# Layer three of a graph network: products with its weights stored in stage two, masks as stationary weights in stage three

### What does this kernel compute?

```python
def sage_conv(h, Wl, b, Wr):
    agg = segment_sum(h[src], dst, N) * inv_deg       # mean over neighbours
    return agg @ Wl.T + b + h @ Wr.T
h = relu(layernorm(x))
h = leaky_relu(sage_conv(h, Wl1, bl1, Wr1), 0.01)     # layer one
for i in range(2):                                    # layers two and three
    h = leaky_relu(sage_conv(h, Wlh[i], blh[i], Wrh[i]), 0.01)
x = x + h
h = relu(layernorm(x)) @ W                            # one head of attention
e = leaky_relu((h @ att_src)[src] + (h @ att_dst)[dst], 0.2)
out = x + segment_softmax_sum(e, h[src], dst) + bias
```

### What does the change do?

- Layer three's weights are applied in stage two, before the sum over neighbours. Where stage two transposed its new tile (two 128x128 transposes with the identity), it now multiplies it with both weight matrices of layer three (two matmuls of 256 columns), into three banks. The left half of the product goes to the table that stage three gathers; VectorE adds the bias to the right half, multiplies by the node's degree and adds the left half (`weigh`), and this is stored in `turned`.
- Stage three starts its bank with the stored tile (identity as the stationary weights) and adds the neighbours by four matmuls with masks as the stationary weights and the gathered rows moving. The result has nodes on the partitions and is deg times the layer's output. VectorE then applies the leaky step, multiplies by the inverse degree (one number per partition) and adds x in one operation for each half. The addition of the own tile, the multiplication with the spread inverse degrees, their load, and the dense matmuls with the bias are gone from stage three.
- Degrees by node come from four transposes between the stages.
- In stage three a tile's nodes are no longer paired on a partition: x is loaded, and `tab` (from stage two) and `tab_c` are stored, in pieces of one row (512 and 528 bytes) and no longer of two. `x1_d` is stored in pairs as before and read in pairs by the fourth stage, which read it row by row. Its buffers become a ring of four, x is loaded earlier, and the steps between engines are fewer.

```diff
+        w_out = sage[:, 6656:8448].rearrange("p (v j d) -> p v j d", v=OWN, j=2)
-        x1b = sage[:, 5376:5888].rearrange("p (b j d) -> p b j d", b=2, j=2)
+        x1b = sage[:, 1792:2816].rearrange("p (r j d) -> p r j d", r=RING, j=2)
...
-        ps_zz = [None, bank[3:5], bank[3:6], bank[3:5]]
+        ps_zz = [None, bank[3:5], bank[3:5]]
+        ps_p = bank[5:8]
+        ps_y = bank[0:4]
+        ps_g = bank[4:6]
...
+        def of_node(a, t):
+            u, q = t // 2, t % 2
+            return [a[:, 2 * q + j, u:u + 1] for j in range(2)]
...
-                    eng.dma_start(xin[:, s.r, :, :], pair_rows(x, s.t)).then_inc(ld, 16)
+                    eng.dma_start(xin[:, s.r, :, :], node_rows(x, s.t)).then_inc(ld, 16)
...
-                    wait(eng, S["t_v"], kept(ph, g.t, RING))
-                    eng.dma_start(inv_b[:, g.r, :], inv_d[g.t, :].partition_broadcast(P)
-                                  ).then_inc(S[f"il{g.r}"], 16)
+                    if ph < LAYERS:
+                        wait(eng, S["t_v"], kept(ph, g.t, RING))
+                        eng.dma_start(inv_b[:, g.r, :], inv_d[g.t, :].partition_broadcast(P)
+                                      ).then_inc(S[f"il{g.r}"], 16)
+                    else:
+                        wait(eng, S["x1_v"], g.t - RING + 1)
+                        load_x(g)
...
-                    eng.dma_start(x1c[:, g.n, :, :], node_rows(x1_d, g.t)).then_inc(S[f"cx{g.n}"], 16)
+                    eng.dma_start(x1c[:, g.n, :, :], pair_rows(x1_d, g.t)).then_inc(S[f"cx{g.n}"], 16)
...
+                to = pair_rows(tab[1], o.t) if ph == 1 else node_rows(tab[0], o.t)
...
-                    eng.dma_start(pair_rows(tab_c, o.t), g_c[:, o.r, :, :]).then_inc(S[f"st{o.r}"], 16)
+                    eng.dma_start(node_rows(tab_c, o.t), g_c[:, o.r, :, :]).then_inc(S[f"st{o.r}"], 16)
...
+                        else:
+                            wait(eng, S["w_v"], o.t - len(ps_p) + 1)
+                            for j in range(2):
+                                m = eng.matmul(ps_p[o.t % len(ps_p)][:, j * TILE:(j + 1) * TILE],
+                                               new_t[:, o.v, j * P:(j + 1) * P],
+                                               wcat[:, LAYERS - 1, :], start=True, stop=True)
...
-                    sums(s, LAYERS)
-                o = s.at(-3)
-                if o.there:
-                    own_there(eng, o, LAYERS)
-                    eng.wait_ge(S["t_v"], ka + o.t + 1)
-                    eng.wait_ge(S["z_a"], kept(LAYERS, o.t, 2))
-                    to = ps_zz[LAYERS][o.b]
-                    eng.matmul(to[:, 0:TILE], ones_b[0:SP, :], b_row[:, :, :].rearrange("p j d -> p (j d)"),
-                               start=True, stop=False)
+                    own_there(eng, s, LAYERS)
+                    wait(eng, S["z_a"], kept(LAYERS, s.t, len(ps_y)))
+                    to = ps_y[s.t % len(ps_y)]
+                    eng.matmul(to[:, 0:TILE], ident[:, :], own_t[:, s.v, :], start=True, stop=False)
+                    eng.wait_ge(S["mask_done"], ka + s.t + 1)
+                    rows_there(eng, s, LAYERS)
                     for j in range(2):
-                        of_j = to[:, j * D:(j + 1) * D]
-                        eng.matmul(of_j, own_t[:, o.v, :].rearrange("p (n j) -> p j n", j=2)[:, j, :],
-                                   wcat[:, LAYERS - 1, D:2 * D], start=False, stop=False)
-                        m = eng.matmul(of_j, agg_t[:, o.r, :].rearrange("p (n j) -> p j n", j=2)[:, j, :],
-                                       wcat[:, LAYERS - 1, 0:D], start=False, stop=(j == 1))
-                    m.then_inc(S["dense_done"], 1)
-                o = s.at(-7)
+                        for n in range(2):
+                            m = eng.matmul(to[:, j * D:(j + 1) * D], mask[:, s.mw[j + n], (1 - n) * P:(2 - n) * P],
+                                           rows[:, s.win[j + n], 0:D], start=False, stop=(j == 1 and n == 1))
+                    m.then_inc(S["agg_done"], 1)
+                o = s.at(-4)
...
+            def weigh(f):
+                eng.wait_ge(S["n_cp"], NG + f.t + 1)
+                eng.tensor_tensor(t_b[:, f.b, :, :], pair(ps_p[f.t % len(ps_p)], D, TILE, D),
+                                  b_bc[:, LAYERS - 1, :].unsqueeze(1).to_broadcast([P, 2, D]), ALU.add
+                                  ).then_inc(S["b_v"], 1)
+                eng.wait_ge(S["b_v"], f.t + 1)
+                wait(eng, S[f"sq{f.v}"], 16 * (NG // OWN + f.uses(OWN)))
+                for j, n in enumerate(of_node(deg_n, f.t)):
+                    m = eng.scalar_tensor_tensor(w_out[:, f.v, j, :], t_b[:, f.b, j, :], n, new_h[:, f.r, j, :],
+                                                 ALU.mult, ALU.add)
+                m.then_inc(S["w_v"], 1)
...
+                    f = s.at(-9)
+                    if ph > 1 and f.there:
+                        weigh(f)
...
-                if o.there:
-                    with_own(o, LAYERS)
...
-                    eng.tensor_tensor(x1[:, f.r, :, :], act[:, f.b, :, :], xin[:, f.r, :, :], ALU.add
-                                      ).then_inc(S["x1_v"], 1)
...
-                if o.there:
-                    mean(o, LAYERS)
+                    for j, n in enumerate(of_node(inv_n, f.t)):
+                        m = eng.scalar_tensor_tensor(x1[:, f.r, j, :], act[:, f.b, j, :], n, xin[:, f.r, j, :],
+                                                     ALU.mult, ALU.add)
+                    m.then_inc(S["x1_v"], 1)
...
-            steps(eng, 6, phase_3)
+            steps(eng, 3, phase_3)
```

More of the change, by code:

```diff
@@ L302, in build @@
         mv = sb("mv", [P, 2, GJ, 2])
+        t_b = sb("t_b", [P, 2, 2, D])
+        deg_n = sb("deg_n", [P, 4, HALF])
+        inv_n = sb("inv_n", [P, 4, HALF])
         std = sb("std", [P, 2, GJ])
@@ L365, in build, with pair @@
         ps_o = bank[4:8]
-        def pair(bk, w=D, stride=D):
-            return bk[:, 0:2 * stride].rearrange("p (j w) -> p j w", j=2)[:, :, 0:w]
+        def pair(bk, w=D, stride=D, at=0):
+            return bk[:, 0:2 * stride].rearrange("p (j w) -> p j w", j=2)[:, :, at:at + w]
         names = ("const_g const_v prep_v prep_ld nat_ld src_ld nxt_ld wt_ld row_ld run_ld "
@@ L384, in build @@
         main = [f"{n}{k}" for n, ring in (("ol", OWN), ("sq", OWN), ("il", RING), ("cl", RING)) for k in range(ring)]
+        general += ["ge_v", "ge_a", "ge_m", "gn_v", "gn_a", "gn_m"]
+        main += ["stx2", "stx3", "dn_v", "y_v", "w_v", "dn_ps"]
         S.update((n, S[of]) for n, of in zip(general, main, strict=True))
@@ L502, in phase @@
                         eng.wait_ge(S["deg_v"], 1)
-                        eng.dma_start(inv_d[:, :].rearrange("(u q) e -> u (q e)", q=2),
-                                      deg[:, :, :].rearrange("u q e -> u (q e)")).then_inc(S["inv_st"], 16)
+                        eng.dma_start(inv_d[:, :].rearrange("(u q) e -> u q e", q=2), in_tile[:, :, 0:TILE]
+                                      ).then_inc(S["inv_st"], 16)
                         eng.wait_ge(S["inv_st"], 16)
+                    o = s.at(-4)
+                    if ph == LAYERS and o.there:
+                        eng.wait_ge(S["x1b_v"], o.t + 1)
+                        eng.dma_start(pair_rows(x1_d, o.t), x1b[:, o.r, :, :]).then_inc(S[f"stx{o.r}"], 16)
                     for g in ahead(s, 2):
@@ L508, in phase @@
                             load(g)
[L509 to L516, removed]
                 if ph == LAYERS:
-                    eng.wait_ge(S["oc_a"], NG)
-                steps(eng, 6 if ph == LAYERS else 0, phase)
+                    eng.wait_ge(S["ot_done"], NG)
+                steps(eng, 4 if ph == LAYERS else 0, phase)
             for r in range(RING):
                 eng.wait_ge(S[f"st{r}"], 16 * (LAYERS * NG // RING))
-            for b in range(2):
-                eng.wait_ge(S[f"stx{b}"], 16 * (NG // 2))
+            for r in range(RING):
+                eng.wait_ge(S[f"stx{r}"], 16 * (NG // RING))
             def phase_c(s):
@@ L693, in norm, with store_t, store_h @@
                 a.then_inc(S["h_a"], 1)
[L695 to L703, removed]
+            def store_t(o, ph):
+                if ph == 1:
+                    eng.wait_ge(S["l_v"], o.t + 1)
+                    of = new_t[:, o.v, :]
+                else:
+                    eng.wait_ge(S["w_v"], o.t + 1)
+                    of = w_out[:, o.v, :, :].rearrange("p j d -> p (j d)")
+                eng.dma_start(turned[ph % 2][o.t * P:(o.t + 1) * P, :], of).then_inc(S[f"sq{o.v}"], 16)
+            def store_h(o, ph):
+                eng.wait_ge(S["n_cp"], (ph - 1) * NG + o.t + 1)
+                to = pair_rows(tab[1], o.t) if ph == 1 else node_rows(tab[0], o.t)
+                eng.dma_start(to, new_h[:, o.r, :, :]).then_inc(S[f"st{o.r}"], 16)
             for ph in range(1, LAYERS):
@@ L720, in phase @@
```

(96 more changed lines are left out.)

40 lines of the change are left out of this document (13 added, 27 removed).

### What did one profiled run look like?

One profiled execution on the slowest core, in us unless ns is written; L12 is line 12 of the kernel. 1 busy time (PEld: TensorE's weight loads), 2 busy tenths in 40 slices (PEclk: granted clock), 3 DMA queues, 4 the chain that ended last, 5 costly groups with the idle time before them and its releaser, 6 DMA issues. The chain is left out here.

```text
span 2481.4 us, 49369 instructions
## 1 busy us (share of the span) xinstructions
PE 1863.2 (75%) x12384; PEld 1624.2 (65%) x12384; DVE 1993.1 (80%) x8196; ACT 1393.1 (56%) x3699; POOL 1604.0 (65%) x1662
## 2 busy tenths in 40 slices
PE   0000788989886788888878999999999566666665
PEld 0000677878775677777767888888888455566555
DVE  7987766666664666666667999999999699999999
ACT  3688344444442232222233666666666689898987
POOL 2011777777775777777757776666663577777774
PEclk9999999999998999999998999999999699998999
DMA  6686688888886888888877888888888488787876
GB/s 197 211 283 238 205 256 245 263 256 256 252 256 183 248 257 253 253 258 252 257 230 204 264 260 251 252 253 254 252 253 238 138 206 208 206 208 203 210 200 179
DMA packets 596345, 579.67 MB, mean 234 GB/s; under 512 B 78763, under 2 KB 556581, under 8 KB 596032
## 3 DMA queue, kind: packets, MB, share of 16 engines
q1 hardware_dynamic: 402272, 337.58, 45.0%
q0 software_dynamic: 52672, 109.59, 20.2%
q10 hardware_dynamic: 141120, 129.32, 15.2%
HBM read 369.23 MB, written 207.75 MB: 233 GB/s over the span
## 5 line engine op out<-in xcount | busy, mean ns | idle before, releaser
L635 POOL DMA_INDIRECT rows<-tab,idx x1215 | 1194.0, 983 | 558.0 <-issue 310.3
L852 PE MATMUL bank<-mask,rows 128*128 128x128 f32 (+1 forms) x3528 | 642.0, 319 | 182.7 <-DMA rows<-tab,idx 159.9
L852 PEld LDWEIGHTS bank<-mask,rows 128*128 128x128 f32 x3528 | 542.1, 194 | 256.7 <-issue 137.7
L1268 DVE TENSOR_TENSOR sage<-bank,sage 128x256 f32<-128x256 f32 x588 | 247.2, 420 | 383.8 <-PE bank L852 382.0
L722 ACT ACTIVATE sage<-bank,b_col 128x256 f32<-128x256 f32 x392 | 185.9, 474 | 571.5 <-PE bank L878 570.7
L635 POOL DMA_INDIRECT rows<-tab_c,idx x405 | 388.2, 959 | 181.7 <-issue 108.8
L1248 DVE TENSOR_SCALAR mask<-iota,dcol 128x256 f32<-128x256 f32 (+1 forms) x1215 | 415.3, 371 | 0.1
L953 PE MATMUL bank<-ident,mask 128*128 128x128 f32 x784 | 138.0, 302 | 159.2 <-ACT mask L782 158.6
L1274 DVE TENSOR_TENSOR sage<-sage 128x256 f32<-128x256 f32 x588 | 247.2, 420 | 1.6 <-DMA sage<-inv_d 1.3
L1279 DVE SCALAR_TENSOR_TENSOR sage<-sage 128x256 f32<-128x256 f32 x588 | 242.8, 413 | 4.6 <-ACT sage L722 4.6
L877 PE MATMUL bank<-sage,wcat 128*128 128x256 f32 x784 | 236.7, 384 | 0.0
(11 more groups left out here) (219 smaller groups left out, 3359.6 us busy)
## 6 DMA issues: line engine op xcount, KB each, us to landing
sage<-inv_d SPq DMA_DIRECT2D x588, 128.0 KB
turned<-sage ACTq DMA_DIRECT2D x392, 128.0 KB
tab<-sage ACTq DMA_DIRECT2D x392, 128.0 KB
sage<-turned SPq DMA_DIRECT2D x392, 128.0 KB, 4.0
tab_c<-sage ACTq DMA_DIRECT2D x196, 132.0 KB
own_w<-tab_c SPq DMA_DIRECT2D x196, 132.0 KB, 2.7
tab<-sage SPq DMA_DIRECT2D x49, 512.0 KB, 3.4
xin<-tab SPq DMA_DIRECT2D x196, 128.0 KB
```

Of the source, the lines that this page charges most:

```text
L635: eng.indirect_dma_start(out=rows[:, s.win[w], 0:width], out_offset=None, in_=table, in_offset=bass.IndirectOffsetOnAxis(ap=idx[:, s.w + w ...
L852: m = eng.matmul(to[:, a:b], rows[:, s.win[w], 0:D], mask[:, s.mw[w], c:c + b - a], start=(w == 1), stop=(w == 2))
L1268: eng.tensor_tensor(agg_t[:, o.r, :], ps[:, 0:TILE], own_t[:, o.v, :], ALU.add).then_inc(S["sum_v"], 1)
```

### How fast was the old version?

| | before |
|---|---|
| median of 3 runs | 2480.31 us (2474.58 to 2480.49) |
| the profiled execution, its own time | 2483.16 us |
| its span in the profile | 2481.4 us |
| VectorE busy | 1993.1 us (80%) |
| TensorE busy, matmuls | 1863.2 us (75%) |
| GpSimd busy | 1604.0 us (65%) |
| ScalarE busy | 1393.1 us (56%) |
| DMA over the span | 234 GB/s |
| sage<-inv_d (inverse degrees, spread) | 588 DMAs of 128.0 KB |
| tab<-sage, turned<-sage, sage<-turned | 392 DMAs of 128.0 KB each |

### What happened to the run time?

Run time went down by 3.5%.

| | before | after |
|---|---|---|
| median | 2479.59 us (4 runs) | 2390.26 us (4 runs, 2387.87 to 2393.78) |
| ratio, 95% interval | | 0.9645 [0.9627, 0.9663] |
| span in the profile | 2481.4 us | 2392.1 us |
| up to the first gather of stage two | 774.1 us | 774.7 us |
| stage two: its first gather to stage three's | 529.1 us | 546.5 us |

The account below looks back on a forecast made before the run. The prediction took stage three to be bound by the cores' own engines, VectorE and TensorE. From 2480 us it took 76 less in stage three, 27 more in stage two and 4 less between stages: 2427 us, between 2380 and 2478.

Parts of the forecast that it names:

- VectorE bounds stage three before the change: Stage three: VectorE, busy 370 of 380 us, loses two operations of 0.41 us; 3.17 falls to about 2.6 us a tile.
- TensorE also had to be relieved: Stage three: TensorE, busy 379 of 380 us, goes from twelve matmuls to nine and comes under about 2.6 us a tile.
- the addition on top of the gathers: Stage three: gathers and DMA engines need 2.6 us each, taken as 2.78 us a tile together; 76 us less.
- Two terms of 2.6 us: Stage three, per tile: VectorE falls to about 2.6 us, and the gathers with their issue need 2.6 us.
- VectorE's own terms: Stage three, per tile: VectorE loses two operations of 0.41 us; one of 0.42 becomes two halves, perhaps 0.55 together.
- 27 us more for a pace of 2.75 us a tile: Stage two: VectorE and TensorE both arrive at the present 2.61 us, single-row stores add DMA work; 2.75 taken, 27 us more.
- TensorE's new work: Stage two: two products of 256 columns replace two transposes; TensorE goes from 2.17 to about 2.6 us a tile.
- the saving: Between the stages: shorter pipelines and the bias's preparation save about 4 us.
- The way to the other side: Stage two at 3.0 us a tile (76 us more), stage three at 2.9 (53 less): 2499 us; slower given 0.10.

### Why was the prediction right in direction and too small in size?

- **VectorE bounds stage three before the change: right.** Leaving out one VectorE operation of 0.41 us a tile (the multiplication by the inverse degrees) took 47 us from the kernel before (2478 to 2431 us). Leaving out three of twelve matmuls, or one sixth of the stage's DMA traffic, took nothing (ratios 0.9993 and 0.9994 to the kernel before).
- **TensorE also had to be relieved: said, but not priced.** The prediction let TensorE come under the new pace with nine matmuls in place of twelve, which it did. That it stood at 2.90 us a tile only came out later: with the VectorE operation gone the stage stopped there, TensorE busy 300 of 300 us, and three matmuls less then took 28 us more of the stage. A change that had left TensorE's work as it was would have stopped at 2.90.
- **The main cause of the outcome:** stage three went from 641.0 to 535.0 us because the change cut the work of both engines that stood above the gathers. Its new pace, 2.65 us a tile (400 us for 151 tiles), is GpSimd's: 313 gathers of 0.97 us and 0.30 us between them fill the 400 us. Leaving out about half of the gathers took 43 us more from the whole kernel (2390 to 2347 us); leaving out a VectorE operation of 0.40 us a tile took nothing. VectorE's own need fell to 2.40 us a tile, the pace once the gathers were halved; it had been 3.17. The two engines account for 79 of the 106 us: with one VectorE operation and three matmuls left out of the kernel before, stage three took 562.2 us at 2.73 us a tile. The change also drops a second VectorE operation, the load of 128 KB a tile and some steps between engines; how these share the other 27 us was not tried.
- **The step that failed: the addition on top of the gathers.** The prediction worked out 2.6 us a tile for the gathers and for the DMA engines each, and then took 2.78 for their meeting and for the shorter pieces. The stage ran at 2.65. This is 0.13 us a tile, 25 of the 37 us that the forecast of 2427 missed. Its ground was the DMA engines' rate at the time, 253 GB/s at a share of 0.87, taken as the most they give. It was the load that the other engines asked for: with the VectorE operation and three matmuls out of the kernel before, the same DMA engines moved 293 GB/s at a share of 0.96. Putting the short pieces back to pairs moved stage three by at most 3 us.
- **Two terms of 2.6 us, and luck in one.** VectorE's own terms (3.17 less twice 0.41, and 0.55 in place of 0.42) give 2.48 us, where the prediction wrote about 2.6; 2.40 was measured, so VectorE was not one of the limits that met. For the gathers it took 270/126 = 2.14 a tile, 1.02 us each and 0.19 us of issue. The stage has 405 gathers for 196 tiles, 2.07 a tile; one that nothing slows takes 0.94 to 0.95 us, with 0.30 us to the next, as at the start of stage three before the change. That makes 2.58. The three readings are each off and cancel: that 2.6 held was luck.
- **Stage two: right in kind, too dear by 10 us.** The forecast was 27 us more for a pace of 2.75 us a tile. Measured were 17.4 us: 14 for a pace of 2.68, and 3.7 at the stage's end. TensorE's new work was taken at 0.43 us a tile net and was 0.63: the products of 256 columns cost 1.03 us a tile where the transposes cost 0.40. VectorE's came as expected, 0.9 us net. Both engines ended just at the gathers' pace (98% and 96% busy). Leaving out half of the product gave back 9 to 11 us of the stage, leaving out the bias addition 6 to 8, and putting the store of single rows back to pairs 2 to 5.
- **Between the stages: the saving is not there.** 4 us less were forecast. The wait of GpSimd before stage three rose from 16.8 to 20.5 us. The one before stage four fell from 55.9 to 18.1 us, but nearly all of this is the pace: the program lets gathers run up to 12 tiles ahead of TensorE, and before the change they did. Stage three's length less 196 times its pace is about 20 us before and 16 after. The two ends cancel, and the rest of the kernel gave 0.7 us.
- **The way to the other side did not open.** It priced stage two at 3.0 us a tile and stage three at 2.9. Stage two stayed at 2.68, since VectorE and TensorE fill the time beside the gathers and do not add to it.

The Trainium skill, in "DMA: Bandwidth & Descriptors", section "Latency and other measured facts", gives about 1 us until the first byte of a DMA that GpSimd issues, and puts it down to GpSimd's own work of issuing it. This trace agrees in size, for the issuing: most gathers keep GpSimd busy for 0.95 us, with 0.30 us to the next. The time to the first byte was not read.

The Trainium skill's page "SBUF — State Buffer", section "A bandwidth-pool intuition that's wrong (but worth ruling out)", says that some VectorE operations lock GpSimd out of a shared port, so that its descriptors are late. In these runs gathers did not take longer as VectorE got busier: 0.96 us with VectorE 65% busy (stage two before the change), 0.97 us with it 95% busy (stage three after it). The section's example is a copy, and the one operation left out of stage three after the change was an addition, so that no run here tests the rule itself.

### What carries over to other kernels?

Rank the limits of a stage by the pace that each engine needs when the others are relieved; their busy shares don't tell it (VectorE, 95% busy at 2.65 us a tile, could do a tile in 2.40), and a gain ends at the next limit in that order. An engine that issues back to back is a floor: here 2.07 gathers a tile at 1.27 us, 2.63 us. Raise it little for others that come near. The prediction raised it by 0.18 and 0.14 us a tile; stage three ran 0.02 us above this floor with VectorE needing 2.40, and stage two 0.07 us above its old pace with TensorE 98% and VectorE 96% busy. A DMA share that the other engines' pace sets is demand and no limit: 0.87 here went to 0.96 once two engines were relieved.

### What did the runs show of the hardware that was not expected?

- A gather's record grows from 0.95 to 1.14 us without a wait in the profile when TensorE paces the stage. With 128 KB a tile less to move the mean stayed at 1.10 us (DMA share 0.93 and 0.78), and with three matmuls less it fell to 1.02 us at a higher share (0.96), so it is not DMA load. These are three gathers in a row of the kernel before without the multiplication by the inverse degrees, 1.45 us from start to start, half of the 2.90 us of a tile:

```profile
1599.41 1.14 POOL L635 DMA_INDIRECT rows<-tab,idx  x1 [0.30 <-issue]
1600.85 1.15 POOL L635 DMA_INDIRECT rows<-tab,idx  x1 [0.30 <-issue]
1602.30 1.14 POOL L635 DMA_INDIRECT rows<-tab,idx  x1 [0.30 <-issue]
```

  That the rest is a wait inside the record is likely, but was not tried by itself.
- TensorE showed busy for 379 of 380 us in stage three before, at a pace of 3.17 us a tile, and could run it at 2.90. The profile models the ends of matmuls, which may fill short gaps; this was not tried.
